# A selective scan on four engines: the identity loaded by itself, Softplus in one visit, group norm, the experts' norm and a halved third step joined in

## The chip, the cores and the metric

One Trainium2 chip, all 8 cores, one launch. Each core takes one of 4 images (64 channels, 32 x 32) and shares it with one other: the two compute the same until the last attention, where each takes half of the queries. The metric is device time of the slowest core in microseconds, the median of several executions.

## The reference, cut to what matters

```python
# twice: a block with a selective scan in four directions (K=4, D_INNER=128, N=16)
xn = _ln(x, ln1_w, ln1_b, 1e-06); xc, z = jnp.split(xn @ in_proj_w.T, 2, axis=-1)
xc = jax.nn.silu(depthwise_conv3x3(xc) + conv_b)
xs = jnp.stack([x_row, x_col, x_row[..., ::-1], x_col[..., ::-1]], axis=1)
dts, Bs, Cs = jnp.split(jnp.einsum('bkdl,kcd->bkcl', xs, x_proj_w), [DT_RANK, DT_RANK + D_STATE], axis=2)
delta = jax.nn.softplus(jnp.einsum('bkrl,kdr->bkdl', dts, dt_proj_w) + dt_proj_b[None, :, :, None])
# along L = 1024: h = exp(dt * A) * h + dt * b * u;  y = sum(h * c)
y = _ln(sum of the four directions, out_norm_w, out_norm_b, 1e-05) * jax.nn.silu(z)
x = x + y @ out_proj_w.T
# then
x = x + involution3x3(_gn(x))               # hid = relu(w_reduce x + b); 9 maps = w_span hid + b_span
t = t + attention(_ln_t(t))                 # 1024 tokens
t = t + experts(_ln_t(t))                   # 8 experts, top 2; its own layer norm (eps 1e-5) of _ln_t(t)
t = t + additive_attention(_ln_t(t)); t = t + lattice_ffn(_ln_t(t))
```

## The kernel before

Everything stays in SBUF and PSUM but for the rows of B and C, which go out to memory and come back broadcast to 64 partitions. The order of every engine's instructions is written by hand, and semaphores join them.

**Start of a layer.** Norm, projection, convolution, Silu; `u_row` is the input of the scan, `u_col` its transpose. TensorE makes the time steps of the first direction in P_m and the first projection in P_b, ScalarE takes Softplus of the steps, VectorE forms du = delta * u, TensorE turns it (`turn_du`, L1554 on), which needs the identity. The identity lies in the one large load of all late weights (L464), for which TensorE waits (L1578) in layer 0.

**The scan.** 32 pairs of states in 4 directions of 8 pairs (`MS`), each pair in two halves `dh` of 64 channels: 64 scans of 128 x 1024 on VectorE (L1132). An even pair (`TURNED`) gets its drive du * b over TensorE: ScalarE scales the turned du in 16 pieces (`scale_du`, L798), TensorE turns them back into P_m or P_b (`turn_drive`, L1566). An odd pair gets it from GpSimd (`drive`, L582), which multiplies du by the row of B loaded by SP. ScalarE computes the decays (`decay_of`, L821). Results are multiplied by C: of even pairs by GpSimd (`times_c`, L599), of odd ones by VectorE out of P_c (L1141), where TensorE has spread C; of pairs 11, 19 and 27 (`SHARED_PAIRS`) GpSimd does one of the two products (`half_times_c`, L590). TensorE adds up (`add_up`, L1450). One step of the loop handles an even pair j and the odd one behind it.

**The other three time steps.** In step 0 TensorE makes them from `u_row` and `u_col`, in P_c, P_y and P_c. ScalarE copies two of them out with the bias (`take_step`, L757), VectorE the last (L1151). Softplus of them is taken later, one each in steps 2, 8 and 16 (`softplus_of`, L772 to L778), between two loads of ScalarE's tables. The second projection (the rows of B and C for `u_col`) follows in P_y; ScalarE copies it out in step 0. ScalarE scales all 16 pieces for pair 2.

**SP's queue.** `load_rows(i)` loads row i (`ROW_LOADS`, 35 per layer) into one of three slots, behind the use of row i - 3. `store_rows(c)` stores the rows of B and C, the second time behind load 3. Between row loads stand the copies that spread the steps and du of the next direction (`spread_steps`, `spread_du`, `upper_steps`, `upper_du`, L493 to L513). GpSimd waits for the latter before the first odd pair of a direction.

**Group norm and taps (L919 on).** TensorE folds the experts' bias (16 matmuls of one column, `fold_bias`) around the small matmuls of the norm; GpSimd prepares the weights of the 9 maps (L654 to L658). TensorE makes a map, VectorE multiplies it by the shifted image (L1304), GpSimd adds three pairs of the nine results, and TensorE sums the six that are left (L1760).

**The experts' choice.** `norm_*` of the tokens, the logits (`top_pe`), then a chain of 15 small steps on VectorE (`top_choose`, `top_weights`). The experts' own norm, of the normed tokens, runs beside it as a whole norm: centering and mean on TensorE, square and root on ScalarE, two products on VectorE. `keep_warm(n)` is n matmuls of 256 columns whose result is not used.

## Time and profile before

| | us |
|---|---|
| runs of the kernel | 672.07, 672.75, 684.27; median 672.75 |
| the profiled execution | 673.58 |
| its span, slowest core (7) | 671.8 |
| other cores | 667.8 to 671.3 |

Times in the rows are from the span's start, on core 7. PE is TensorE, ACT ScalarE, DVE VectorE, POOL GpSimd, SP the engine that issues the transfers. A float32 matmul stands in the rows as two passes. "idle before <- releaser" names what ended a wait. The first layer's scans run from 36.6 to 222, the second's from 254.8 to 441.5, the group norm and the taps to 472, the experts' choice from 515 to 532.

### The profile page before, as it was taken

The page shows a single profiled execution, that of the slowest core. Times are in us where ns is not written, and L with a number is a line of the kernel's source. Part 1 is how long each engine was busy: PE and PEld are TensorE (multiplying, and loading weights), DVE is VectorE, ACT ScalarE, POOL GpSimd, SP SyncE. Part 2 cuts the span into 40 slices and gives each one's busy share as a digit, 9 for nine tenths or more (in the row PEclk, how much of TensorE's full clock was granted, in tenths as well). Part 3 has the DMA queues.
Part 4 walks back from the last instruction along what each step waited for, and adds up shares of the span by engine and source line. Part 5 has one row for each costly group of instructions (what it writes and reads, how often), then busy time and mean ns, then how long its engine had stood idle before and what let it go on. Part 6 is the DMA issues. An engine that isn't in the chain of part 4 may idle for free.

```text
span 671.8 us, 7613 instructions; the slowest of 8 cores (667.8 to 671.8 us)
## 1 busy us (share of the span) xinstructions
PE 545.0 (81%) x2611; PEld 286.7 (43%) x2611; DVE 528.7 (79%) x553; ACT 509.4 (76%) x903; POOL 392.6 (58%) x194
## 2 busy tenths in 40 slices
PE   8877587768869886878767787899699998888986
PEld 3543343435333242434332443335397733433464
DVE  3689998998999576999899899954542655789755
ACT  5799898797994489888989889531366654999952
POOL 2789989889898068998989988924132000000000
PEclk9899887887889999887899788998989799999999
DMA  8755844826632005566483573200000050000000
GB/s 253 251 125 111 191 122 119 192 79 156 145 95 62 1 0 123 116 168 128 108 196 103 137 177 94 64 1 0 0 1 1 19 141 0 1 1 1 1 1 9
DMA packets 16663, 58.65 MB, mean 87 GB/s; under 512 B 3144, under 2 KB 3656, under 8 KB 16368
## 3 DMA queue, kind: packets, MB, share of 16 engines
q1 hardware_dynamic: 16624, 58.15, 35.3%
q8 instruction: 21, 0.34, 0.2%
q14 instruction: 18, 0.15, 0.1%
HBM read 47.49 MB, written 1.21 MB: 72 GB/s over the span
## 4 chain that ended last, share of the span: by engine, by line
PE 25%; ACT 24%; DVE 7%; issue 3%; POOL 2%; DMA 1%; SPq 0%; DVEq 0%; ACTq 0%; POOLq 0%
ACT fourth L798 8%; PE P_y L1450 3%; PE P_m L1566 2%; PE P_b L1566 2%; PE P_y L1806 2%; ACT P_b L821 2%; ACT delta L1010 2%; ACT soft L1010 2%; ACT P_m L821 2%; ACT spare L1010 2%; ACT fourth L1010 1%; PE P_b L1833 1%; PE P_m L1797 1%; DVE state L1132 1%; PE P_c L1833 1%
## 5 line engine op out<-in xcount | busy, mean ns | idle before, releaser
L798 ACT ACTIVATE fourth<-padded,b_turned 128x128 f32<-128x128 f32 x480 | 147.7, 389 | 16.5 <-PE P_b L1566 16.4
L599 POOL TENSOR_TENSOR prod<-prod,spare 128x1024 f32<-128x1024 f32 x42 | 98.3, 2360 | 9.1 <-DVE prod L1132 9.0
L1566 PE MATMUL P_m<-shared_weights,fourth 128*128 128x128 f32 x256 | 45.9, 337 | 64.1 <-ACT fourth L798 64.0
L1450 PE MATMUL P_y<-state,shared_weights 128*64 128x512 f32 x288 | 78.9, 669 | 12.2 <-DVE state L1141 6.7
L1132 DVE TENSOR_TENSOR_SCAN prod<-spare,P_m 128x1024 f32<-128x1024 f32 x32 | 73.0, 2283 | 14.5 <-ACT spare L821 14.0
L1132 DVE TENSOR_TENSOR_SCAN state<-P_m,fourth 128x1024 f32<-128x1024 f32 x32 | 72.9, 2277 | 9.6 <-issue 4.3
L1566 PEld LDWEIGHTS P_m<-shared_weights,fourth 128*128 128x128 f32 x256 | 36.3, 172 | 90.7 <-ACT fourth L798 86.0
L1132 DVE TENSOR_TENSOR_SCAN prod<-spare,P_b 128x1024 f32<-128x1024 f32 x32 | 72.3, 2261 | 0.0
L1450 PE MATMUL P_y<-prod,shared_weights 128*64 128x512 f32 x288 | 69.3, 598 | 0.0
L1132 DVE TENSOR_TENSOR_SCAN state<-P_b,nrm 128x1024 f32<-128x1024 f32 x30 | 68.2, 2273 | 0.0
L1141 DVE TENSOR_TENSOR state<-state,P_c 128x1024 f32<-128x1024 f32 (+1 forms) x60 | 67.8, 1168 | 0.0
L599 POOL TENSOR_TENSOR prod<-prod,fourth 128x1024 f32<-128x1024 f32 x22 | 51.4, 2357 | 6.7 <-DVE prod L1132 6.6
L582 POOL TENSOR_TENSOR fourth<-soft,spare 128x1024 f32<-128x1024 f32 x20 | 47.4, 2371 | 5.0 <-issue 2.0
L582 POOL TENSOR_TENSOR nrm<-soft,spare 128x1024 f32<-128x1024 f32 x20 | 47.3, 2367 | 2.1 <-DMA soft<-soft 2.1
L1566 PE MATMUL P_b<-shared_weights,fourth 128*128 128x128 f32 x256 | 46.6, 343 | 1.0 <-DVE state L1132 0.9
L821 ACT ACTIVATE P_m<-lqhk,A_neg 128x1024 f32<-128x1024 f32 x32 | 35.6, 1111 | 11.8 <-DVE prod L1132 11.7
L692 ACT ACTIVATE spare<-P_m 128x256 f32<-128x256 f32 (+2 forms) x16 | 6.5, 411 | 47.4 <-PE P_m L1704 27.1
L1566 PEld LDWEIGHTS P_b<-shared_weights,fourth 128*128 128x128 f32 x256 | 40.9, 182 | 2.2 <-DVE state L1132 2.0
L821 ACT ACTIVATE spare<-delta,A_neg 128x1024 f32<-128x1024 f32 x34 | 38.7, 1138 | 2.1 <-DVE prod L1132 2.1
L1450 PEld LDWEIGHTS P_y<-state,shared_weights 128*64 128x64 f32 x288 | 19.9, 154 | 47.3 <-issue 37.2
L1450 PEld LDWEIGHTS P_y<-prod,shared_weights 128*64 128x64 f32 x288 | 20.5, 138 | 41.7 <-issue 41.0
L821 ACT ACTIVATE spare<-lqhk,A_neg 128x1024 f32<-128x1024 f32 x32 | 36.6, 1143 | 0.0
(347 smaller groups left out, 1136.5 us busy)
## 6 DMA issues: line engine op xcount, KB each, us to landing
spare<-bc_store SPq DMA_DIRECT2D x94, 256.0 KB, 4.8
fourth<-bc_store SPq DMA_DIRECT2D x46, 256.0 KB, 4.5
soft<-soft SPq DMA_DIRECT2D x18, 256.0 KB, 5.5
shared_weights<-in_shared_w SPq DMA_DIRECT2D x1, 3892.0 KB, 24.8
lqhk<-delta SPq DMA_DIRECT2D x12, 256.0 KB, 6.1
delta<-gate_store SPq DMA_DIRECT2D x4, 512.0 KB, 9.9
delta<-delta SPq DMA_DIRECT2D x6, 256.0 KB, 6.9
delta<-in_pick_w SPq DMA_DIRECT2D x1, 1024.0 KB, 11.2
```

Of the source, the lines that this page charges most:

```text
L582: nc.gpsimd.tensor_tensor(drives_of[dh], (du_high if dh else du_low)[:, kk % 2, :], slots[load % 3], ALU.mult).then_inc(drive_out.sem, 1)
L599: last = nc.gpsimd.tensor_tensor(place(pair, dh), place(pair, dh), slots[load % 3], ALU.mult)
L798: last = nc.scalar.activation(to, du, ACT.Identity, scale=b_turned[:, kk // 2, n:n + 1])
L821: nc.scalar.activation((kept_decays if kept else spread_decays)[dh], step_high[:, kk, :] if dh else step_low[:, kk % 2, :], ACT.Exp, scale ...
L1010: nc.scalar.activation(sums[g % 4][:, :, 0:N], sums[g % 4][:, :, 0:N], ACT.Tanh).then_inc(pair_tanh.sem, 1)
L1132: nc.vector.tensor_tensor_scan(place(pair, dh)[:, back], decay[:, back], drive[:, back], 0.0, ALU.mult, ALU.add).then_inc(scanned.sem, 1)
L1141: return nc.vector.tensor_tensor(to, to, P_c[:, part], ALU.mult)
L1450: return nc.tensor.matmul(out[:, part], lhsT, rhs[:, part], start=start, stop=stop)
L1566: last = nc.tensor.transpose((P_m, P_b)[dh][:, b * 128:b * 128 + 128], turned_drive[:, dh, b * 128:b * 128 + 128], sw("ident"))
L1797: last = nc.tensor.transpose(P_m[:, j * 128:j * 128 + 128], expd[:, n % 2, j * 128:j * 128 + 128], sw("ident"))
L1806: last = nc.tensor.matmul(P_y[:, n * 128:n * 128 + 128], g_one[:, j, :], expd_T[:, n % 2, j * 128:j * 128 + 128], start=j == 0, stop=j == ...
L1833: last = nc.tensor.matmul((P_b, P_c)[r][:, halves[h]], w[:, (2 * e + r) * 128:(2 * e + r + 1) * 128], x_parts[:, h, :], start=i == 0, stop ...
```

## The change

Loads: the identity's 128 columns come by themselves before the scan (`turn_in`). The other late weights (7,656 columns) come in 16 parts of 479, one behind each of row loads 4 to 19 of layer 0; the select table follows row load 20. `store_rows(1)` moves behind load 7.

Time steps: the three go through PSUM straight into Softplus (`take_step`), with one pair of table loads in step 0. The decays of pair 2 come ahead. The third step is made in two halves, the second behind VectorE's late pieces; two matmuls of zeros stand ahead of it. VectorE scales the late half of pair 2 (`scale_late(2)`) as it did that of pair 0, and its addition goes. The second projection moves behind the turns for pair 2 into P_c, its copies into step 2, and `second_part(1)` behind GpSimd's step 2.

Group norm: the weights of the maps are made by VectorE, ahead of its part of the norm. `keep_warm` stands where bias folds did; nine of these move behind the first two score matmuls. Taps: GpSimd adds four pairs, TensorE sums five results, one of them ahead of the last map.

Experts' norm: the normed tokens have mean 0 and variance v / (v + 1e-5), so its root is taken from the variance v that is there: 1 / sqrt(1.00001 v + 1e-10) (`expert_root`), and multiplied by the centered tokens. The second norm's matmuls go; four `keep_warm` matmuls take their place.

Flags, sizes and the new constant `eps10` are left out below.

```diff
 HID = C // 4
-TAP_PAIRS = 3
+TAP_PAIRS = 4
...
+EPS = 1e-5
...
 SCAN_COLS = SHARED["ident"][0]
+TURN_COLS = SHARED["center2"][0]
+LATE_LOADS = 16
+LATE_COLS = -(-(SHARED_COLS - TURN_COLS) // LATE_LOADS)
...
 du_mm, du_act = flag("du_mm", KD + 1), flag("du_act", KD)
-scaled, scaled_half, drive_turned = flag("scaled", PAIRS // 2), flag("scaled_half", 2), flag("drive_turned", PAIRS)
+scaled, scaled_half, drive_turned = flag("scaled", PAIRS // 2), flag("scaled_half", 3), flag("drive_turned", PAIRS)
...
     sp.dma_start(LW[0][:], layer_w[0]).then_inc(layer_in[0].sem, 16)
+    sp.dma_start(SW[:, SCAN_COLS:TURN_COLS], shared_w[:, SCAN_COLS:TURN_COLS]).then_inc(turn_in.sem, 16)
...
-    sp.dma_start(pick[:], select_w).then_inc(late_in.sem, 16)
-    sp.dma_start(SW[:, SCAN_COLS:], shared_w[:, SCAN_COLS:]).then_inc(late_in.sem, 16)
...
         store_rows(0)
-        for i in range(4):
+        for i in range(LOADS):
             load_rows(i)
-        store_rows(1)
-        for i in range(4, LOADS):
-            load_rows(i)
+            if t == 0 and 4 <= i < 4 + LATE_LOADS:
+                at = TURN_COLS + (i - 4) * LATE_COLS
+                late = slice(at, min(at + LATE_COLS, SHARED_COLS))
+                sp.dma_start(SW[:, late], shared_w[:, late]).then_inc(late_in.sem, 16)
+            if t == 0 and i == 4 + LATE_LOADS:
+                sp.dma_start(pick[:], select_w).then_inc(late_in.sem, 16)
+            if i == 7:
+                store_rows(1)
...
                 drive(j + 3, 1)
-            if j == 0:
-                pool.wait_ge(drive_out.sem, drive_out.at(t, 4))
+            if j == 2:
+                pool.wait_ge(drive_out.sem, drive_out.at(t, 6))
...
     nc.gpsimd.memset(ones, 1.0).then_inc(cleared.sem, 1)
-    pool.wait_ge(late_in.sem, late_in.at())
-    pool.wait_ge(c_mm.sem, c_mm.at(LAYERS - 1))
-    pool.wait_ge(on_out.sem, on_out.at(LAYERS - 1))
-    nc.gpsimd.tensor_copy(span_parts, sw("span")).then_inc(weights_ready.sem, 1)
-    pool.wait_ge(weights_ready.sem, SPAN_ONE)
-    for g in (1, 3):
-        rows = slice(32 * g, 32 * g + 32)
-        last = nc.gpsimd.tensor_tensor(span_parts[rows], sw("span")[rows], span_parts[rows], ALU.subtract)
-    last.then_inc(weights_ready.sem, 1)
...
             act.wait_ge(dt_mm.sem, dt_mm.at(t, kk + 2))
-            nc.scalar.activation(delta[:, kk, :], (P_y, P_c)[kk % 2][:], ACT.Identity,
-                                 bias=lw(t, "dt_b", ORDER[kk], 1)).then_inc(soft_in.sem, 1)
+            nc.scalar.activation(delta[:, kk, :], (P_c if kk == 1 else P_y)[:], ACT.Softplus,
+                                 bias=lw(t, "dt_b", ORDER[kk], 1)).then_inc(delta_out.sem, 1)
...
         nc.scalar.preload_act_table_set("natural_log_exp_and_others")
-        def softplus_of(kk):
-            nc.scalar.preload_act_table_set("softplus")
-            if kk + 1 < KD:
-                act.wait_ge(soft_in.sem, soft_in.at(t, kk))
-            else:
-                act.wait_ge(soft_last.sem, soft_last.at(t))
-            nc.scalar.activation(delta[:, kk, :], delta[:, kk, :], ACT.Softplus).then_inc(delta_out.sem, 1)
-            nc.scalar.preload_act_table_set("natural_log_exp_and_others")
...
         decay_of(0, 1)
-        act.wait_ge(scaled_half.sem, scaled_half.at(t))
+        act.wait_ge(scaled_half.sem, scaled_half.at(t, 2))
...
+        decay_of(2, 0)
+        decay_of(1, 1)
+        decay_of(2, 1)
+        nc.scalar.preload_act_table_set("softplus")
         take_step(1)
-        decay_of(1, 1)
...
-        scale_du(first + 2, 0, 2 * TB).then_inc(scaled.sem, 1)
-        decay_of(2, 0)
-        decay_of(2, 1)
-        act.wait_ge(proj_mm.sem, proj_mm.at(t))
-        nc.scalar.copy(parts[0:64, 1, :], P_y[0:64]).then_inc(part_col.sem, 1)
-        act.wait_ge(bc_written.sem, bc_written.at(t, 16))
-        act.wait_ge(part_two.sem, part_two.at(t, 1))
-        nc.scalar.copy(bc_rows[:], P_y[64:128]).then_inc(bc_copied.sem, 1)
+        scale_du(first + 2, 0, TB).then_inc(scaled.sem, 1)
+        take_step(3)
+        nc.scalar.preload_act_table_set("natural_log_exp_and_others")
...
             decay_of(j + 1, 0)
+            if j == 2:
+                act.wait_ge(proj_mm.sem, proj_mm.at(t))
+                nc.scalar.copy(parts[0:64, 1, :], P_c[0:64]).then_inc(part_col.sem, 1)
+            if j == 2:
+                decay_of(j + 1, 1)
...
-            decay_of(j + 1, 1)
+            if j != 2:
+                decay_of(j + 1, 1)
+            if j == 2:
+                act.wait_ge(bc_written.sem, bc_written.at(t, 16))
+                act.wait_ge(part_two.sem, part_two.at(t, 1))
+                nc.scalar.copy(bc_rows[:], P_c[64:128]).then_inc(bc_copied.sem, 1)
...
                 nc.scalar.copy(ysum[:], P_y[:]).then_inc(y_out.sem, 1)
-            if j == 2:
-                softplus_of(1)
-            if j in (MS, 2 * MS):
-                softplus_of(j // MS + 1)
             if j == 4:
-                act.wait_ge(late_in.sem, late_in.at())
+                act.wait_ge(turn_in.sem, 16)
...
     norm_act(n_ffn, "eps5")
-    square(n_expert.cen, n_expert.sq, n_expert.turn, P_m, sq, n_expert.pieces, n_expert.banks)
-    top_exp_act(top_expert, E2)
-    inverse_root(n_expert.var, n_expert.rs, n_expert.turn, "eps5", P_b, rs, n_expert.pieces, n_expert.banks)
-    act.wait_ge(n_expert.out.sem, n_expert.out.at(n_expert.turn))
+    for h, part in enumerate(n_ffn.pieces):
+        nc.scalar.activation(expert_root[:, part], P_b[:, n_ffn.banks[h]], ACT.Ln, scale=1 + EPS,
+                             bias=sw("eps10")).then_inc(expert_rs.sem, 1)
+        act.wait_ge(expert_rs.sem, 2 * h + 1)
+        nc.scalar.activation(expert_root[:, part], expert_root[:, part], ACT.Exp,
+                             scale=-0.5).then_inc(expert_rs.sem, 1)
+    act.wait_ge(expert_out.sem, expert_out.at())
...
+    top_exp_act(top_expert, E2)
...
             dve.wait_ge(drive_turned.sem, drive_turned.at(t - 1))
-        late_du = P_y[:, HALF:].rearrange("p (b h d) -> p h b d", h=2, d=DH)
-        for h in range(2):
-            to = turned_drive[:, h, HALF:].rearrange("p (b q d) -> p q b d", q=2, d=DH)
-            for q in range(2):
-                n = TB // 2 * 2 * NS + q * MS
-                by = b_turned[:, 0, n:n + (TB // 2 - 1) * 2 * NS + 1:2 * NS]
-                last = nc.vector.tensor_tensor(to[:, q], late_du[:, h], by.unsqueeze(2).broadcast_to(
-                    [128, TB // 2, DH]), ALU.mult)
-            last.then_inc(scaled_half.sem, 1)
+        def scale_late(m):
+            late_du = P_y[:, HALF:].rearrange("p (b h d) -> p h b d", h=2, d=DH)
+            for h in range(2):
+                to = turned_drive[:, h, HALF:].rearrange("p (b q d) -> p q b d", q=2, d=DH)
+                for q in range(2):
+                    n = TB // 2 * 2 * NS + q * MS + m
+                    by = b_turned[:, 0, n:n + (TB // 2 - 1) * 2 * NS + 1:2 * NS]
+                    last = nc.vector.tensor_tensor(to[:, q], late_du[:, h], by.unsqueeze(2).broadcast_to(
+                        [128, TB // 2, DH]), ALU.mult)
+                if m == 0:
+                    last.then_inc(scaled_half.sem, 1)
+            if m:
+                last.then_inc(scaled_half.sem, 1)
+        scale_late(0)
...
-            dve.wait_ge(exp_out.sem, n + 1)
+            dve.wait_ge(exp_out.sem, n + 2 if n % UNITS == 3 else n + 1)
...
                 scan(back, first + j, dh)
-            scan(back, first + j + 1, 0)
             if j == 0:
-                dve.wait_ge(dt_mm.sem, dt_mm.at(t))
-                nc.vector.tensor_scalar(delta[:, KD - 1, :], P_c[:], lw(t, "dt_b", ORDER[KD - 1], 1), None,
-                                        ALU.add).then_inc(soft_last.sem, 1)
-            scan(back, first + j + 1, 1)
+                dve.wait_ge(du_act.sem, du_act.at(t, 1))
+                dve.wait_ge(drive_turned.sem, nth_unit(2 * first + 1))
+                scale_late(2)
+            for dh in range(2):
+                scan(back, first + j + 1, dh)
...
         step(11, nc.vector.tensor_tensor(w_out[3], w, per_token(7, f, n), ALU.mult))
-        if first_norm:
-            norm_piece(n_expert, normed2, 0)
...
-        if first_norm:
-            norm_piece(n_expert, normed2, 1)
...
     dve.wait_ge(late_in.sem, late_in.at())
+    dve.wait_ge(c_mm.sem, c_mm.at(LAYERS - 1))
+    nc.vector.tensor_copy(span_parts, sw("span")).then_inc(weights_ready.sem, 1)
+    dve.wait_ge(weights_ready.sem, SPAN_ONE)
+    for g in (1, 3):
+        rows = slice(32 * g, 32 * g + 32)
+        last = nc.vector.tensor_tensor(span_parts[rows], sw("span")[rows], span_parts[rows], ALU.subtract)
+    last.then_inc(weights_ready.sem, 1)
...
     norm_dve(n_ffn, normed)
+    for h, part in enumerate(n_ffn.pieces):
+        dve.wait_ge(expert_rs.sem, 2 * h + 2)
+        nc.vector.tensor_tensor(normed2[:, part], P_m[:, n_ffn.banks[h]], expert_root[:, part],
+                                ALU.mult).then_inc(expert_out.sem, 1)
...
-        dve.wait_ge(n_expert.out.sem, n_expert.out.at(n_expert.turn))
+        dve.wait_ge(expert_out.sem, expert_out.at())
...
             for part in parts:
-                last = half((P_y, P_c)[kk % 2], W_dt[:, t, ORDER[kk] * DI:(ORDER[kk] + 1) * DI],
+                last = half(P_c if kk == 1 else P_y, W_dt[:, t, ORDER[kk] * DI:(ORDER[kk] + 1) * DI],
...
             pe.wait_ge(prep_out[1].sem, 2)
-            pe.wait_ge(late_in.sem, late_in.at())
+            pe.wait_ge(turn_in.sem, 16)
...
         turn_drive(first, 0)
-        pe.wait_ge(scaled_half.sem, scaled_half.at(t))
+        pe.wait_ge(scaled_half.sem, scaled_half.at(t, 2))
...
-        time_steps(2).then_inc(dt_mm.sem, 1)
-        pe.wait_ge(soft_in.sem, soft_in.at(t, 1))
-        time_steps(3).then_inc(dt_mm.sem, 1)
-        pe.wait_ge(soft_in.sem, soft_in.at(t, 2))
-        product(P_y, lw(t, "xproj", 128, 128), u_col[:]).then_inc(proj_mm.sem, 1)
-        pe.wait_ge(soft_last.sem, soft_last.at(t))
+        for _ in range(2):
+            nc.tensor.matmul(P_y[0:DH, halves[0]], zeros[:], SW[:, 0:HALF], start=True, stop=True)
+        time_steps(2, halves[:1])
+        pe.wait_ge(scaled_half.sem, scaled_half.at(t))
+        time_steps(2, halves[1:]).then_inc(dt_mm.sem, 1)
+        pe.wait_ge(delta_out.sem, delta_out.at(t, 3))
...
+        pe.wait_ge(delta_out.sem, delta_out.at(t, 4))
+        time_steps(3).then_inc(dt_mm.sem, 1)
...
                 turn_drive(pair + 2, dh)
-            if j == 0:
-                pe.wait_ge(part_col.sem, part_col.at(t))
-                pe.wait_ge(bc_copied.sem, bc_copied.at(t))
...
                 turn_du(kk + 1, P_c, range(TB))
+            if j == 0:
+                product(P_c, lw(t, "xproj", 128, 128), u_col[:]).then_inc(proj_mm.sem, 1)
+                pe.wait_ge(delta_out.sem, delta_out.at(t))
...
                 pe.wait_ge(du_act.sem, du_act.at(t, kk + 2))
+            if j == 0:
+                pe.wait_ge(part_col.sem, part_col.at(t))
+                pe.wait_ge(bc_copied.sem, bc_copied.at(t))
...
         if t + 1 == LAYERS:
+            pe.wait_ge(late_in.sem, late_in.at())
...
                 last.then_inc(f.tr.sem, 1)
-    fold_bias(7, 10)
-    pe.wait_ge(cleared.sem, ONES)
-    nc.tensor.matmul(P_m[:, 0:HALF], sw("b_reduce"), ones, start=True, stop=False)
+    keep_warm(1)
...
-    fold_bias(10, 14)
+    pe.wait_ge(cleared.sem, ONES)
+    nc.tensor.matmul(P_m[:, 0:HALF], sw("b_reduce"), ones, start=True, stop=False)
+    keep_warm(1)
...
-    fold_bias(14, 2 * E2).then_inc(fold_mm.sem, 1)
+    keep_warm(2)
...
         nc.tensor.matmul(P_y[:, 0:HALF], sw("ident"), tapped[i], start=i == 0,
-                         stop=i == TAPS - 1).then_inc(tap_sum.sem, 1)
-    for tap in range(TAPS):
+                         stop=i == 2 * TAP_PAIRS - 2).then_inc(tap_sum.sem, 1)
+    for tap in range(TAPS - 1):
         kernel_map(tap)
-    for i in (0, 2, 6, 7, 4, 8):
-        sum_taps(i, (tap_out.sem, i + 1) if i >= 2 * TAP_PAIRS else (tap_pair.sem, i // 2 + 1))
+    sum_taps(0, (tap_pair.sem, 1))
+    kernel_map(TAPS - 1)
+    for i in (2, 4, 8, 6):
+        sum_taps(i, (tap_out.sem, TAPS) if i == TAPS - 1 else (tap_pair.sem, i // 2 + 1))
...
     scores(1)
+    fold_bias(7, 2 * E2).then_inc(fold_mm.sem, 1)
...
     top_pe(top_expert, normed, E2, "Wr")
-    norm_pe(n_expert, normed, n_ffn.out, 1, turn=n_ffn.turn)
+    keep_warm(4)
...
```

## Rows read from the trace of the kernel before

**Rows 1.** Busy time by stage: stretch, length, PE, PEld, DVE, ACT, POOL, clock, DMA share, GB/s

```profile
36.60:224.00 187.40, 144.04 (x618) 69.88 (x616) 176.07 (x96) 157.62 (x324) 165.54 (x72) 0.89 0.51 123
...
254.80:441.00 186.20, 142.49 (x609) 69.44 (x608) 175.46 (x95) 158.68 (x324) 168.58 (x74) 0.90 0.54 126
```

**Rows 2.** Waits of DVE in 36 to 224: us in total, times, longest

```profile
DVE prod L1132 <- ACT spare L821: 7.5, 4, 2.2
...
DVE state L1132 <- ACT P_m L821: 1.8, 2, 1.1
```

**Rows 3.** Waits of DVE in 254 to 441

```profile
DVE prod L1132 <- ACT spare L821: 6.5, 4, 2.2
DVE state L1132 <- issue: 4.3, 1, 4.3
```

**Rows 4.** Timeline of ACT: start, length, line, operation, count [idle before]

```profile
24.84 1.27 ACT L766 ACTIVATE delta<-P_m,layer_weights 128x512 f32<-128x512 f32 x2
...
42.13 1.10 ACT L757 ACTIVATE delta<-P_y,layer_weights 128x1024 f32<-128x1024 f32 x1
43.13 4.78 ACT L798 ACTIVATE fourth<-padded,b_turned 128x128 f32<-128x128 f32 x16
...
60.79 1.28 ACT L772 ACT_TABLE_LOAD   x1
62.08 1.06 ACT L777 ACTIVATE delta<-delta 128x1024 f32<-128x1024 f32 x1
...
451.93 0.20 ACT L922 ACTIVATION_READ_ACCUMULATOR X<-P_b 64x1 f32 x1
```

**Rows 5.** Timeline of DVE

```profile
33.10 1.42 DVE L1116 TENSOR_TENSOR fourth<-P_y,b_turned 128x256 f32<-128x256 f32 x4 [4.79 <-PE P_y L1559]
...
43.29 1.26 DVE L1151 TENSOR_SCALAR delta<-P_c,layer_weights 128x1024 f32<-128x1024 f32 x1
...
46.66 2.32 DVE L1141 TENSOR_TENSOR state<-state,P_c 128x1024 f32<-128x1024 f32 x2
49.16 2.29 DVE L1132 TENSOR_TENSOR_SCAN prod<-spare,P_m 128x1024 f32<-128x1024 f32 x1 [0.18 <-PE P_m L1566]
...
449.42 0.69 DVE L1175 TENSOR_TENSOR nrm<-nrm,spare 128x512 f32<-128x512 f32 x1 [0.55 <-ACT spare L700]
...
528.43 0.22 DVE L1246 TENSOR_TENSOR padded<-b_turned,w_bf 128x64 f32<-128x64 f32 x1
```

**Rows 6.** Timeline of POOL in layer 0's scan stage

```profile
38.62 2.35 POOL L582 TENSOR_TENSOR fourth<-soft,spare 128x1024 f32<-128x1024 f32 x1 [1.95 <-issue]
...
85.08 2.36 POOL L582 TENSOR_TENSOR nrm<-soft,fourth 128x1024 f32<-128x1024 f32 x1 [1.32 <-DMA soft<-soft]
...
107.79 2.37 POOL L582 TENSOR_TENSOR nrm<-soft,spare 128x1024 f32<-128x1024 f32 x1
```

**Rows 7.** Timeline of PE

```profile
31.12 1.94 PE L1559 MATMUL P_y<-shared_weights,soft 128*128 128x128 f32 x8 [2.38 <-issue]
...
109.70 3.06 PE L1450 MATMUL P_y<-state,shared_weights 128*64 128x512 f32 x8
...
453.03 0.38 PE L1738 MATMUL P_m<-col,shared_weights 128*128 128x1 f32 x2
...
457.11 2.07 PE L1745 MATMUL P_m<-padded,shared_weights 128*128 128x512 f32 x2 [0.45 <-DVE padded L1294]
...
465.05 4.45 PE L1760 MATMUL P_y<-soft,shared_weights 128*128 128x512 f32 x10
...
526.30 3.81 PE L1461 MATMUL P_y<-shared_weights 128*128 128x256 f32 x12
```

**Rows 8.** DMA issues over the span: count, KB of one, median us to landing

```profile
spare<-bc_store SPq DMA_DIRECT2D x94, 256.0 KB, 4.8
...
shared_weights<-in_shared_w SPq DMA_DIRECT2D x1, 3892.0 KB, 24.8
```

**Rows 9.** Stage table, columns as in rows 1

```profile
454.00:456.00 2.00, 2.00 (x10) 1.97 (x10) 0.00 (x0) 0.80 (x3) 1.94 (x2) 0.50 0.00 0
```

19 lines of the change are left out of this document (10 added, 9 removed).

## Prediction

> **What bounds the kernel now.** I read first the busy time by stage. In the two scan stages VectorE works 176.1 of 187.4 us and 175.5 of 186.2, GpSimd 165.5 and 168.6, ScalarE 157.6 and 158.7 [rows 1]. VectorE sets the pace there and GpSimd is close behind. All that can be won in a scan stage is VectorE's idle time, 11.3 and 10.7 us. Then its waits: 7.5 + 1.8 us behind ScalarE in layer 0 and 6.5 in layer 1 [rows 2, 3]; 4.3 more at the start of layer 1 have another cause (below). The two short stages, group norm with the taps and the choice of experts, are chains of small steps. There each step counts that the next one waits for.
>
> The profiled execution took 673.58 us for a span of 671.8; the median of the runs shown is 672.75. I sum against the former and take the same difference off the median.
>
> **Softplus in one visit, per layer.** Removed on ScalarE: two Identity copies of 1.10, and three passes inside the scan, each a table load, a Softplus and a table load, 3.65 us from one start to the next [rows 4]. Added: three Softplus out of PSUM and one pair of loads. Such a Softplus isn't in the trace at 1,024 columns: below by the Identity, 1.10, above by the two half ones, 1.27 [rows 4]; I take 1.1, the same tile from the same memory. So 13.1 us become 5.9. Half of the scaling for pair 2 (8 of 16 pieces, 4.78 us together [rows 4], so 2.4) moves to VectorE, four instructions of the kind that took 1.42, and VectorE's own 1.26 addition goes [rows 5]: 9.6 us less for ScalarE, 0.2 more for VectorE.
>
> What it is worth: ScalarE's waits for VectorE are slack, so only VectorE's waits of rows 2 and 3 count. They stand at the first pair after each removed pass (at most 2.2 each), and at pair 3. Not all go. At pairs 11, 19 and 27 GpSimd takes one product from VectorE; its chain (two products, a drive, the half product, then TensorE's sum, 3.06 at a low clock [rows 6, 7]) ends some 15 us after the first scan of the pair ahead, where VectorE by itself would ask for it after 14.3 (four scans of 2.2, one product of 1.1, two scans [rows 5]). So about 1 us of wait stays or comes, twice per layer, under the name of GpSimd or TensorE. Of rows 2 and 3 I give the removed passes 7.5 us in layer 0 and 5.5 in layer 1, and count 7.5 - 2.8 = 4.7 and 5.5 - 2.5 = 3, before the costs below.
>
> New: TensorE now does the second projection and the sum of pair 1 after the turns for pair 2, and both results leave P_c only in step 2. The sum ends about 0.6 late for pair 3's first scan, the copies of P_c about 0.2 late for pair 3's product: 0.5 in each layer. The two zero matmuls (2.1 us) lie in TensorE's wait for VectorE's late half and cost nothing.
>
> **The start of layer 0.** TensorE begins to turn du at 31.12 after 2.38 idle; the late load, the last one issued at the start, took 24.8 us and was what it waited for [rows 7, 8]. With the identity by itself, the turn can start where that idle time began, at 28.75. ScalarE and the first scan follow by 2.4. What is late next: GpSimd's first drive, at 38.62 [rows 6], which waits for the row that goes out to memory and back, a chain from 28.3 that doesn't move. VectorE's four late pieces (1.42) lie in that gap. Pair 1's first scan goes from 41.08 to about 40.5 (39.4 to 41); without the addition behind it, pair 2's (49.16 [rows 5]) comes two scans and two products later, 4.4 + 2.3 + waits of 0.3, at 47.5: 1.6 earlier (0.8 to 2.2). ScalarE's new order (two decays, load, two Softplus, eight pieces, then TensorE's turn) ends at 47 to 47.8, the same instant.
>
> In layer 1 the same wait for the row stands in front of pair 1's scan (4.3 us [rows 3]). The four pieces hide in it, and the 1.26 addition behind it goes: 1.1.
>
> **The late parts.** 3,892 KB less 64 for the identity in 16 parts is 239 KB each, one behind each of row loads 4 to 19 of layer 0, issued by SP (0.6 us each) in front of later loads and of the copies of steps and du. One at the old load's rate (3,892 KB in 24.8 us beside others [rows 8]) is 1.5 us of the DMA engines at most; the old load shared them, so I take 1.0. A row load has slack: it is issued three loads ahead, and GpSimd needs some 9.3 us for the two in between, against 1.1 + 4.8 to land [rows 8]. The upper half of du has none: GpSimd already waits 1.32 us for it at 85.08 [rows 6]. Two parts stand in that chain: 1 to 3 us later, 2 as I take it. VectorE asks for that drive about 3 us after it now ends, but it comes 3.1 us earlier itself, so I count 1.2 us in layer 0 (0 to 2.5). If GpSimd's cover were gone, each part would cost its 1.0 to 1.5 directly.
>
> Layer 0: 1.6 + 4.7 - 0.5 - 1.2 = 4.6. Layer 1: 1.1 + 3 - 0.5 = 3.6. The other moves here (second_part behind step 2, store_rows behind load 7, the copy of bc_rows in step 2) have 5 us or more until they are asked for, and the store no longer holds back load 4, which gives GpSimd 0.8.
>
> **Group norm.** The mean's matmul starts at 453.03 [rows 7], behind three fold matmuls and the bias, where ScalarE had its input ready at 452.13 [rows 4]; the variance's is 0.6 late in the same way. But the span weights, made on GpSimd so far beside all this, now stand on VectorE between its last product of the layer (done at 450.11 [rows 5]) and the negated mean: one copy and two subtractions of 1,152 columns. VectorE has no such rows; by its 1,024-column product (1.13 [rows 5]) the subtractions are 1.3 each at most, the copy 0.6 to 1.3 (I take 1.1): 3.7 (3.0 to 3.9). VectorE is free at 453.8, where the mean was there at 453.35 and would now be at 452.5. So of the 1.5 us that TensorE's order wins, 1.2 go back: 0.3 (0 to 1.0). Further, the granted clock was 0.5 from 454 to 456 [rows 9] and on to 460, and the reduce matmul took 2.07 for two passes [rows 7], 1.03 at the higher level. Full matmuls stand now where one-column ones did; by half a chance for 1.0 I take 0.5.
>
> **Taps.** The sums on TensorE after the last map are six, of which the first five took 4.45 [rows 7], and VectorE's addition waits for them. Now one is done ahead of the last map and four are left: 0.9 and a little, 1.0 (0.5 to 1.7). GpSimd's fourth pair (1.3) ends before its sum is due, as that comes last.
>
> **Experts' norm.** Removed: four matmuls of TensorE ahead of the warm-keeping ones, and two pieces of the norm in VectorE's chain. That chain ended at 528.65 [rows 5], but six warm-keeping matmuls (twelve passes) ran from 526.30 for 3.81 [rows 7] and held the transposes until 529.95. Four new matmuls take the norm's place; at the low clock they last as long as it did and 0.5 is won, at the high one 1.7. I take 0.9. ScalarE's table load for Gelu comes off the chain with it. The late bias folds lie in a wait of TensorE before the first turn of the attention: nothing, up to 1 us of gain or loss by the clock.
>
> **Sum.** 4.6 + 3.6 + 0.8 + 1.0 + 0.9 = 10.9, so 673.58 becomes 662.7 and the median 661.8.
>
> **A rule weighed.** The loads of ScalarE's tables: behind the load at 60.79 (1.28) the Softplus starts at 62.08 [rows 4], so a switch costs 1.29. The Trainium skill (ScalarE: Activation LUTs, "What ACT_TABLE_LOAD costs") puts a drain of about 1.38 us on top, 2.66 for every switch. By that rule the four switches saved per layer would be worth more to ScalarE, but that is slack, while the one that now stands between the decays and the first Softplus would push pair 2 back by 1.4 in layer 0 and 0.5 in layer 1: 663.7 instead of 661.8. The row shows no drain, and I go by it.
>
> **Rivals.** (a) GpSimd becomes the bound: it worked 165.5 of 187.4, and with 9.3 us of VectorE's waits gone the stage would be 178. For: its drives end only 3 us ahead of their scans, and the late parts strike it first. Against: its own idle time in the stage is 21.9 us. Then 4 us of the scan gains go: 6.9 less, 665.9. (b) More is won: the du chain isn't late, the shared pairs cost nothing new, the clock stays high. 1.2 + 2.5 + 0.5 + 0.8 on top: 15.9 less, 656.9. For: where the new matmuls stand, the low clock lasted only some 7 us. Against: GpSimd's chain at pair 11. (c) Slower: the late parts hold up every row load. It decides once a part delays a landing by over 3.4 us, the row's slack; then GpSimd loses about 1.6 us with each of the 16 parts, 26 us against 11 won: 688. Against: the DMA engines were busy only 0.51 of that stage [rows 1]. (d) The identity isn't what the first turn waited for, and the start gains nothing: 1.6 less, 663.4.
>
> **How the numbers follow.** (forecast) 0.46, (a) 0.22, (b) 0.20, (c) 0.04, (d) 0.04, and 0.04 for something unseen on either side. The range reaches half through (b) and all of (a): 657 to 668.5. A measurement of this kernel can tell about 2% from no change, which is 13.5 us: below 659.3. That is (b) and the edge of the forecast, 0.25; slower by 2%, over 686.2, is (c) and a little, 0.05; within, 0.70.
>
> **What would show it.** After: the first turn of du near 28.8 and no wait of 2.4 there; pair 2's first scan near 47.5; ScalarE with one pair of loads in 40 to 50 and none until the layer's end; VectorE's waits behind ScalarE down to about 2 us a layer and new ones behind GpSimd's or TensorE's pair 11; GpSimd's wait for the upper half of du over 2 us; layer 0's scans ending near 217, 5 us early; the first Gelu 11 us before its time now. It would be wrong if VectorE's idle time in the scan stages stays above 9 us each, or if the negated mean comes later than 3.5 us after the last product.

## The result, and the profile after

The changed kernel took 670.14 us (median of 8 runs, 666.78 to 672.05) beside 672.75 before: a ratio of 0.9957, 95% interval 0.9939 to 0.9975. The gain is 2.6 us where 10.9 were forecast, and the time lies 1.6 above the range. The profiled execution took 670.5 us. Its cores differ more than those of before (667.8 to 671.8); span and granted clock of three of them:

```profile
core 0: 660.6 us, clock 0.937
core 1: 668.5 us, clock 0.918
...
core 7: 662.4 us, clock 0.930
```

The time is that of the slowest core, core 1 here; in other runs it was another core. So beside the median this text uses the core mean: the mean of the eight spans, over a kernel's runs. Ratios and core means, but not medians, leave out the executions in which the cores of one die ran longer at a lower granted clock. The core mean fell from 668.2 (17 runs of the kernel before, from the rounds of the first four experiments) to 664.3 (8 runs): 3.9 us. The slowest core lay 2.6 above it before and 3.2 after. The rows below are core 7's, the core whose rows stand ahead of the prediction. They flatter the change: core 7 went from 671.8 to 662.4 here, the mean of the cores in the same two executions from 670.4 to 663.8, and the former execution lay 2.2 above its kernel's core mean. Where it matters, the mean over the cores of the profiled execution is given. Core 7's TensorE, GpSimd and VectorE at the start (columns here and below: start, length, engine, line, operation, tiles, count, idle time before and what ended it):

```profile
28.07 1.07 PE L1571 MATMUL P_y<-shared_weights,soft 128*128 128x128 f32 x8
...
31.03 1.07 PE L1578 MATMUL P_m<-shared_weights,fourth 128*128 128x128 f32 x8 [1.02 <-ACT fourth L788]
```

```profile
36.54 2.36 POOL L592 TENSOR_TENSOR fourth<-soft,spare 128x1024 f32<-128x1024 f32 x1 [1.42 <-issue]
```

```profile
47.04 2.29 DVE L1138 TENSOR_TENSOR_SCAN prod<-spare,P_m 128x1024 f32<-128x1024 f32 x1 [1.19 <-PE P_m L1578]
```

The first turn of du starts at 28.07 with no wait, where it was 31.12 behind 2.38 idle [rows 7]. It also takes 1.07 where it took 1.94, as does the first turn for the scans (31.03; before it took 1.91): without the idle time TensorE stayed at the higher of its two clock levels (the granted clock from 31 to 34 us was 0.50 before and is 1.00 now). GpSimd's first drive, which was not to move, comes at 36.54 instead of 38.62 [rows 6]; but that is core 7, and over the cores it moved from 37.8 to 37.5, 0.3 us. The first scan moves from 36.0 to 33.0 (means over the cores, from the timeline of VectorE). Pair 2's is at 47.04, behind 1.19 us of wait for TensorE. That looks like the 47.5 forecast, but over the cores it went from 48.7 to 48.4 only, with 1.6 us of wait: of the 3.0 us won at the first scan, 0.3 are left at pair 2.

Then the waits. First VectorE's in layer 0's scans (us in total, times, longest), then in layer 1's:

```profile
DVE prod L1138 <- ACT spare L811: 4.0, 5, 1.4
DVE prod L1138 <- PE P_m L1578: 2.8, 2, 1.6
DVE state L1138 <- PE P_y L1462: 2.4, 2, 2.2
```

```profile
DVE prod L1138 <- ACT spare L811: 3.8, 3, 1.7
```

Behind ScalarE it waits 4.0 and 3.8 us instead of 7.5 and 6.5 [rows 2, 3]. These figures are not alike, as the wait for the first decay or turn, at the first scan of a layer, has nothing to do with Softplus. It was in both figures of before, 2.06 in layer 0 and 1.73 in layer 1; in layer 0 this is the line:

```profile
36.58 2.29 DVE L1132 TENSOR_TENSOR_SCAN prod<-spare,P_m 128x1024 f32<-128x1024 f32 x1 [2.06 <-ACT spare L821]
```

After, it stands under TensorE's name in layer 0 (1.6 of the 2.8) and in the 3.8 of layer 1 (1.75). Without it ScalarE's waits went from 5.4 to 4.0 and from 4.8 to 2.0. New is the 1.2 behind TensorE at pair 2. Now GpSimd at the two changes of direction in layer 0 (its drives for pairs 9 and 17), and SyncE's queue ahead of the second one (copies and loads as issued; L526 are the late parts, L507 and L518 the lower and upper copies of du):

```profile
85.34 2.38 POOL L592 TENSOR_TENSOR nrm<-soft,fourth 128x1024 f32<-128x1024 f32 x1 [3.85 <-DMA soft<-soft]
...
127.53 2.36 POOL L592 TENSOR_TENSOR fourth<-soft,fourth 128x1024 f32<-128x1024 f32 x1 [2.64 <-issue]
133.32 2.34 POOL L592 TENSOR_TENSOR nrm<-soft,fourth 128x1024 f32<-128x1024 f32 x1 [3.43 <-DMA soft<-soft]
```

```profile
115.68 1.09 SPq L488 DMA_DIRECT2D fourth<-bc_store  x2
116.81 0.57 SPq L526 DMA_DIRECT2D shared_weights<-in_shared_w  x1
117.49 1.38 SPq L507 DMA_DIRECT2D soft<-soft  x2
121.68 0.46 SPq L512 DMA_DIRECT2D delta<-delta  x1
122.19 1.35 SPq L488 DMA_DIRECT2D spare<-bc_store  x2
123.59 0.57 SPq L526 DMA_DIRECT2D shared_weights<-in_shared_w  x1
127.42 0.48 SPq L518 DMA_DIRECT2D soft<-soft  x1
```

The upper half of du lands at 85.34, behind 3.85 us of wait, where the wait was 1.32 [rows 6]. That is the 2 us and more of the prediction. But the same stands again at 133.32, with another 2.64 one drive earlier: three parts lie in SyncE's queue ahead of these copies and between them (one at 116.81, one at 123.59, one ahead of the steps' copies). The prediction's sum had one such place. The stage table of core 7 (stretch, length, PE, PEld, DVE, ACT, POOL, clock, DMA share, GB/s) for the two scan stages and for 115 to 160:

```profile
32.20:217.40 185.20, 141.86 (x608) 68.58 (x607) 174.09 (x96) 150.05 (x311) 168.08 (x73) 0.90 0.65 150
252.30:432.60 180.30, 141.51 (x607) 68.92 (x607) 173.83 (x96) 149.77 (x310) 168.50 (x74) 0.91 0.55 130
115.00:160.00 45.00, 32.95 (x130) 17.14 (x130) 39.30 (x21) 35.67 (x81) 38.93 (x18) 0.77 0.72 166
```

VectorE is busy 174.1 and 173.8 us in the two stages, but layer 0's takes 185.2 and layer 1's 180.3. In 115 to 160, VectorE works 39.3 of 45 us and TensorE's clock is at 0.77. From first to last scan, the mean over the cores went from 183.2 to 185.5 us in layer 0 and from 183.6 to 180.9 in layer 1. So layer 0 lost 2.3 where 3.0 were to be won (4.6 less the 1.6 of the start). The first Gelu is at 523.06, before at 532.01:

```profile
523.06 0.69 ACT L980 ACTIVATE soft<-P_b,b1g 128x512 f32<-128x512 f32 x1 [0.36 <-PE P_c L1854]
```

### The profile page after: what moved, and what is told of

The parts are those of the page before. It is cut to its first block, busy times and chain, and to the rows that moved or that the text cites. A ratio compares the mean times of both kernels' runs of the same rounds, so it can differ in the third digit from the quotient of the medians.

```text
span 668.5 us, 7628 instructions; the slowest of 8 cores (660.6 to 668.5 us)
## 1 busy us (share of the span) xinstructions
PE 552.2 (83%) x2621; PEld 285.8 (43%) x2621; DVE 531.7 (80%) x562; ACT 489.8 (73%) x873; POOL 388.2 (58%) x192
## 3 DMA queue, kind: packets, MB, share of 16 engines
HBM read 47.49 MB, written 1.21 MB: 73 GB/s over the span
## 4 chain that ended last, share of the span: by engine, by line
PE 27%; ACT 23%; DVE 8%; issue 2%; POOL 2%; DVEq 0%; ACTq 0%; POOLq 0%
ACT fourth L788 8%; PE P_y L1462 5%; PE P_m L1578 3%; DVE prod L1138 3%; PE P_b L1578 2%; PE P_y L1826 2%; ACT P_m L811 2%; ACT delta L1009 2%; ACT P_b L811 2%; ACT soft L1009 2%; ACT spare L1009 2%; ACT fourth L1009 1%; PE P_b L1854 1%; PE P_y L1473 1%; PE P_m L1817 1%
## 5 line engine op out<-in xcount | busy, mean ns | idle before, releaser
L788 ACT ACTIVATE fourth<-padded,b_turned 128x128 f32<-128x128 f32 x464 | 142.9, 388 | 11.0 <-PE P_b L1578 11.0
L1462 PE MATMUL P_y<-state,shared_weights 128*64 128x512 f32 x288 | 80.4, 680 | 12.5 <-POOL state L600 5.8
L1462 PEld LDWEIGHTS P_y<-state,shared_weights 128*64 128x64 f32 x288 | 20.1, 154 | 48.4 <-issue 38.2
L1578 PEld LDWEIGHTS P_b<-shared_weights,fourth 128*128 128x128 f32 x256 | 39.5, 177 | 2.4 <-DVE state L1138 2.3
```

The lines of the kernel that those rows point to most:

```text
L788: last = nc.scalar.activation(to, du, ACT.Identity, scale=b_turned[:, kk // 2, n:n + 1])
L1462: return nc.tensor.matmul(out[:, part], lhsT, rhs[:, part], start=start, stop=stop)
L1578: last = nc.tensor.transpose((P_m, P_b)[dh][:, b * 128:b * 128 + 128], turned_drive[:, dh, b * 128:b * 128 + 128], sw("ident"))
```

## The experiments

Theory A: the 16 late parts, in SyncE's queue ahead of the copies of du and steps, hold up GpSimd and by it layer 0's scans. Its rival, theory B: the new order of ScalarE and TensorE costs what is missing. Twelve kernels were run. Each is compared with the kernel before, run on the same chip in the same rounds (medians 671.99 to 672.39). The core mean of the kernel before was 668.2, 667.8 and 667.7 in the three groups of rounds (the first four experiments, the next four, the last four), so a difference of half a microsecond between groups means nothing. The results:

```
kernel                                     median us  ratio to before, 95%       core mean
changed kernel                               670.14   0.9957 (0.9939 to 0.9975)    664.3
late weights behind layer 0's loads          663.77   0.9865 (0.9840 to 0.9890)    658.7
late weights at the start, as before         665.78   0.9896 (0.9873 to 0.9919)    661.3
kernel before, 16 parts                      673.26   1.0019 (0.9994 to 1.0044)    668.6
kernel before, late weights behind           668.91   0.9939 (0.9915 to 0.9963)    664.6
ten parts, away from the copies              664.86   0.9867 (0.9846 to 0.9888)    658.7
six parts, at the copies                     667.95   0.9931 (0.9910 to 0.9952)    662.8
16 parts of 8 KB                             663.08   0.9860 (0.9847 to 0.9873)    658.5
scans alone, late weights behind             664.86   0.9886 (0.9872 to 0.9900)    661.4
three parts, second change of direction      665.52   0.9912 (0.9890 to 0.9933)    660.6
three parts, first change of direction       663.79   0.9871 (0.9850 to 0.9891)    659.4
a Softplus behind the scaled pieces          671.83   1.0000 (0.9988 to 1.0012)    668.6
span weights on GpSimd                       665.06   0.9903 (0.9878 to 0.9927)    660.5
```

### Four places for the late weights

The changed kernel, with all of it behind layer 0's row loads:

```diff
                 for i in range(LOADS):
                     load_rows(i)
-                    if t == 0 and 4 <= i < 4 + LATE_LOADS:
...
-                        sp.dma_start(SW[:, late], shared_w[:, late]).then_inc(late_in.sem, 16)
-                    if t == 0 and i == 4 + LATE_LOADS:
-                        sp.dma_start(pick[:], select_w).then_inc(late_in.sem, 16)
...
+                if t == 0:
+                    sp.dma_start(SW[:, TURN_COLS:], shared_w[:, TURN_COLS:]).then_inc(late_in.sem, 16)
+                    sp.dma_start(pick[:], select_w).then_inc(late_in.sem, 16)
```

> The changed kernel with its 16 late parts and the pick load taken out from between the row loads of layer 0 and issued in one load behind the last of them, where SyncE has nothing else to issue for 48 us. Theory A (the parts, ahead of the copies of du and steps, hold up GpSimd and so the layer-0 scans): GpSimd's waits for DMA in layer 0 fall from 8.4 us to 3 or less, the scans of layer 0 take 182 us or less from first to last where they take 184 to 188 now, and the time falls by 3 to 5 us, to about 666. Theory B (the new order of ScalarE and TensorE in the scans costs what was lost; the parts are innocent): the time stays at 670, and the scans of layer 0 at 184 or more.

The changed kernel with one load at the start, as before (identity in it, so that the first turn waits for it; the parts between the row loads go, as above):

```diff
-            sp.dma_start(SW[:, SCAN_COLS:TURN_COLS], shared_w[:, SCAN_COLS:TURN_COLS]).then_inc(turn_in.sem, 16)
...
+            sp.dma_start(pick[:], select_w).then_inc(late_in.sem, 16)
+            sp.dma_start(SW[:, SCAN_COLS:], shared_w[:, SCAN_COLS:]).then_inc(late_in.sem, 16)
```

> The changed kernel with the late weights loaded as in the kernel before: one load of 3,892 KB at the start, identity among it, nothing late between the row loads. Theory A: the start is 3 us later again, but the layer-0 scans take 182 us or less from first to last, so about 668 to 669, GpSimd's DMA waits about 2 us. Theory B: the start is lost and nothing is won back, 673.

The kernel before, with only the loads of the changed one (the diff of the change ahead of the prediction, its part in `sync`, and TensorE's waits for `turn_in` and `late_in`):

> The kernel before with only the loads changed: identity by itself, the other late weights in 16 parts behind row loads 4 to 19 of layer 0. Theory A: the start wins 3 us, the parts cost 4 to 6 in the scans of layer 0: 673 to 676, no gain or slower. Theory B: the start is won and nothing is lost, 669.5 to 670.

The kernel before, with the loads of the first of these experiments:

> The kernel before with only the loads changed: identity by itself, the other late weights in one load behind the last row load of layer 0. Both theories expect the start alone to be won, 669.5 to 670; theory A expects it 4 us or more ahead of the same kernel with the 16 parts, theory B expects the two to be level.

Theory A held in all four, though its figures were too high: 666 and 668 to 669 expected for the first two, and 669.5 to 670 for the fourth, whose distance to the third (4 us or more) came out at 4.35. Nor did GpSimd's waits for transfers in layer 0 fall to 3 us: over the cores they were 8.5 with the parts and 5.3 without (4.2 before the change). The parts cost the new scans 5.6 us of core mean (664.3 against 658.7; 6.4 by the medians, from different rounds) and the old ones 4.0 (668.6 against 664.6). Theory B's 670 for the first and 673 for the second came out as 663.8 and 665.8. Of the loads alone, the kernel before gets nothing with the parts and 3.6 without. The first of the four is faster than both kernels of this case: 663.77. On its core 7, GpSimd's drives at the same two places, then the stretch 115 to 160; the line of the one load is core 6's:

```profile
82.56 2.35 POOL L589 TENSOR_TENSOR nrm<-soft,fourth 128x1024 f32<-128x1024 f32 x1 [1.47 <-DMA soft<-soft]
...
127.38 2.36 POOL L589 TENSOR_TENSOR nrm<-soft,fourth 128x1024 f32<-128x1024 f32 x1 [0.62 <-DMA soft<-soft]
```

```profile
115.00:160.00 45.00, 33.76 (x152) 17.58 (x152) 44.13 (x25) 37.93 (x84) 42.92 (x20) 0.89 0.62 143
```

```profile
shared_weights<-in_shared_w SPq DMA_DIRECT2D x1, 3828.0 KB, 18.7
```

The drives start 2.8 and 5.9 us earlier than with the parts. VectorE works 44.1 of the 45 us instead of 39.3, with the clock at 0.89 instead of 0.77. The whole load lands 18.7 us after its issue (19.5 on core 7), in a stretch in which SyncE issues nothing else for 45 us.

### Which parts, and bytes or issues

Ten parts stay in place, six go behind; then the complement:

```diff
-                    if t == 0 and 4 <= i < 4 + LATE_LOADS:
+                    if t == 0 and i in EARLY_PARTS:
```

with `EARLY_PARTS` (4, 5, 6, 10 to 15, 19), then (7, 8, 9, 16, 17, 18); the other parts are issued one behind the other, with the pick load, where the whole load was. And all 16 in place, but of 16 columns:

```diff
-                        at = TURN_COLS + (i - 4) * LATE_COLS
-                        late = slice(at, min(at + LATE_COLS, SHARED_COLS))
+                        at = TURN_COLS + (i - 4) * 16
+                        late = slice(at, at + 16)
```

> The changed kernel with ten of its 16 late parts where they were (behind row loads 4 to 6, 10 to 15 and 19), and the six that stood in front of or between the copies of steps and du (behind row loads 7, 8, 9, 16, 17, 18) issued behind the last row load of layer 0, with the pick load. Theory A1 (only a part in the chain from the new time steps to du's upper half costs, since that chain has no slack): all but 1 us of what the 16 parts cost comes back, 664 to 665. Theory A2 (the bytes cost wherever they go, as the DMA engines are shared with every row load): ten sixteenths of the cost stay, 667 to 668.

> The complement: only the six parts behind row loads 7, 8, 9, 16, 17 and 18 stay in front of or between the copies of steps and du; the other ten go behind the last row load of layer 0. Theory A1: nearly the whole cost of the 16 parts is there, 669 to 670, and GpSimd waits 7 us or more for the copies of du in layer 0. Theory A2: six sixteenths of it, 665.5 to 666.5.

> The changed kernel with its 16 parts in their places cut to 16 columns each (8 KB instead of 239 KB), and the rest with the pick load in one load behind the last row load of layer 0. It tells issuing from bytes. If the bytes of the parts delay what is queued behind them: 664 to 665, as with all parts behind. If SyncE's 0.6 us for each issue ahead of the next load or copy is what costs: 668 to 670.

The ten cost nothing (658.7, as with none), the six 4.1 of the 5.6. That is theory A1 by kind and not A2, which had the ten cost 667 to 668; but the six's median, 667.95, lies between the ranges of the two (669 to 670 and 665.5 to 666.5). Parts of 8 KB in all 16 places cost nothing either (658.5). So it is the bytes ahead of a copy that has no slack, and not SyncE's time for issuing them. With the six, all eight cores took 183.7 to 185.4 us for layer 0's scans, with none 179.5 to 181.9. The remaining 1.5 us between six and sixteen are not explained: GpSimd's drives come only 0.5 and 1.2 us later with the sixteen than with the six. Where the upper half of du is waited for, the start of GpSimd's drive in us (mean of the cores, from its timeline):

```
                       pair 9   pair 17
no parts                 82.7     127.8
ten, away                82.5     128.0
sixteen of 8 KB          82.7     127.6
six, at the copies       85.6     133.0
all sixteen              86.1     134.2
```

Then three parts alone, `EARLY_PARTS` (16, 17, 18), and (7, 8, 9):

> Only the three late parts behind row loads 16, 17 and 18 stay in place (in front of or between the copies of steps 2 and du 2); the other thirteen and the pick load go behind the last row load of layer 0. The six parts in both chains cost some 4 us. Theory 2 (the second chain carries it: in the trace GpSimd waits for the row and then for du's upper half, 2.6 and 3.4 us, at 125 to 133, and VectorE idles 4 us more at pairs 14 to 21): 3 us or more over 663.8, so 666.5 to 667.5. Theory 1 (each chain costs alike, by my working 2 us of delay and 1.2 of time in each): 665.

> The counterpart: only the three parts behind row loads 7, 8 and 9 stay in place. Theory 2: under 1 us over 663.8. Theory 1: 665. The prediction's step (the upper half of du in this first chain, 1.2 us) also says 665.

Three parts at the second change cost 1.9 us of core mean, three at the first 0.7. The second looks the dearer, as theory 2 (the second place carries the cost) says, but its 3 us didn't come, and the difference of 1.2 us rests on six and three runs. The delay is alike: the drive for pair 9 comes at 86.1 with the three at the first change, 3.4 late, and that for pair 17 at 131.7 with the three at the second, 3.9 late. The 1.2 that the prediction had for the first was on the high side. Together the six cost 4.1, more than 1.9 and 0.7. That fits the slack between them: GpSimd waits for VectorE's product 3.7 us in layer 0 with no parts and 1.5 with six (mean over the cores, from the waits of GpSimd), so it may be that delay of the first place uses up what covers the second. Why the sum is exceeded by this much was not measured by itself.

### The scans by themselves

The late weights behind, the scans as changed, everything after layer 1's scans as before:

```diff
-TAP_PAIRS = 4
+TAP_PAIRS = 3
...
-n_attn, n_ffn, n_add = (Norm(turn, quarters) for turn in range(3))
+n_attn, n_ffn, n_expert, n_add = (Norm(turn, quarters) for turn in range(4))
...
+            nc.gpsimd.tensor_copy(span_parts, sw("span")).then_inc(weights_ready.sem, 1)
```

> Identity by itself and the late weights in one load behind layer 0's row loads, Softplus in one visit as in the changed kernel, but group norm, span weights, taps, bias folds and the experts' norm as in the kernel before. Against the same loads with the old scans it gives the scans' part by itself, against the same loads with everything changed the part of the short stages. My terms as predicted: short stages 2.7, so 666.5; scans 7.8 (without the start), so 661. Theory from the stages of the traces (short stages 2.9, scans 3.0): 666 to 667.

Against the same loads with old scans (664.6) the scans give 3.2 us, against everything changed (658.7) the short stages give 2.7. The medians fit the first (668.91 and 664.86) and give only 1.1 for the second (664.86 and 663.77), within what their intervals allow. So of the prediction's terms the short stages stood by the core mean and the scans didn't. Expected were 666.5 by the former and 661 by the latter; the median, 664.86, lies between. Where the idle time of VectorE is, ahead of which pair, in us (each figure is the sum over the timeline of VectorE in one profiled execution, mean of the cores):

```
pair                      0    1    2    3   4-7  8-9  10-13 14-19 20-21 22-31  sum
layer 0, before          1.9  0.1  0.2  1.2  1.8  0.8  1.9   0.2   2.3   0.5   10.9
  late weights behind    1.6  2.2  0.0  0.0  1.0  0.3  1.7   0.4   2.3   0.4   10.1
  and new scans          1.6  1.2  1.2  0.1  0.8  0.0  1.2   0.1   1.0   1.1    8.4
  changed kernel         1.6  1.1  1.6  0.1  0.8  0.4  1.7   2.2   3.3   0.7   13.4
layer 1, before          1.7  3.9  0.0  0.0  0.8  0.3  1.6   0.5   2.4   0.3   11.5
  late weights behind    1.7  3.1  0.0  0.0  0.3  0.1  2.0   0.6   2.2   1.0   11.0
  and new scans          1.7  2.1  0.3  0.3  1.0  0.3  1.2   0.2   1.1   0.4    8.6
```

The earlier start alone already took the waits at pairs 3 to 7 (3.0 to 1.0 in layer 0) and gave back 2.1 at pair 1, behind GpSimd. What the visit of Softplus then saved at pairs 10 to 21 (2.1 in layer 0, 2.3 in layer 1) came back in part at pair 2. There, on core 2 of the scans alone (ScalarE, TensorE, then VectorE):

```profile
39.62 1.28 ACT L830 ACT_TABLE_LOAD   x1
40.92 1.11 ACT L763 ACTIVATE delta<-P_c,layer_weights 128x1024 f32<-128x1024 f32 x1
...
42.93 2.44 ACT L794 ACTIVATE fourth<-padded,b_turned 128x128 f32<-128x128 f32 x8
```

```profile
42.08 1.22 PE L1457 MATMUL P_c<-parts,pick_bc 64*128 64x512 f32 x2 [2.21 <-ACT delta L763]
43.23 3.78 PE L1457 MATMUL P_y<-u_col,W_dt 128*128 128x512 f32 x4
46.80 1.44 PE L1573 MATMUL P_m<-shared_weights,fourth 128*128 128x128 f32 x8
```

```profile
48.35 2.29 DVE L1139 TENSOR_TENSOR_SCAN prod<-spare,P_m 128x1024 f32<-128x1024 f32 x1 [1.76 <-PE P_m L1573]
```

ScalarE's pieces for pair 2 are done at 45.37 (42.93 and 2.44). The turn that they are for starts at 46.80, as it stands behind the last time steps (43.23, 3.78 us at the lower clock level, 0.50), and VectorE waits 1.76 for it. The next kernel puts those time steps behind the turn:

```diff
                 take_step(1)
-                take_step(2)
...
                 scale_du(first + 2, 0, TB).then_inc(scaled.sem, 1)
+                take_step(2)
                 take_step(3)
```

and on TensorE `time_steps(3)` behind `turn_drive(2, 0)` and `(2, 1)`.

> Late weights behind the last row load of layer 0, and the second of the three Softplus put behind ScalarE's eight scaled pieces for pair 2, with TensorE's last time steps behind its turns for pair 2. VectorE waits 1.2 to 1.9 us there for that turn in layer 0 and 0.3 in layer 1. If the Softplus passes in front of the pieces set that wait: 1 to 1.5 us less, 662.5. If TensorE's own chain (zero matmuls, time steps 2, the spread for pair 1) sets it: 663.8 as before, or more.

The time is 671.83, 8 us more (9.9 by the core mean), and neither account fits. The wait at pair 2 did go (0.2 and 0.0 us), so what was moved had set it, and not the zero matmuls, the earlier time steps and the spread for pair 1, which stayed. In the rows above TensorE's last time steps held the turn by 1.4 us (45.37 to 46.80); what ScalarE's pass, moved as well, would be worth by itself is not known. But pair 3 got 5.8 in layer 0 and 4.7 in layer 1. ScalarE, then VectorE, on core 2:

```profile
50.45 1.11 ACT L754 ACTIVATE delta<-P_y,layer_weights 128x1024 f32<-128x1024 f32 x1 [5.69 <-PE P_y L1459]
```

```profile
46.12 2.28 DVE L1135 TENSOR_TENSOR_SCAN prod<-spare,P_m 128x1024 f32<-128x1024 f32 x1
...
55.78 2.29 DVE L1135 TENSOR_TENSOR_SCAN state<-P_m,fourth 128x1024 f32<-128x1024 f32 x1 [5.21 <-PE P_y L1459]
```

ScalarE waits 5.69 us for the last time steps, and with them the products of the first pairs come late to TensorE's sum, which pair 3's scan waits 5.21 for. On six of the eight cores TensorE's granted clock was low all through both stages too (0.77 and 0.79 on core 7, with 0.91 in the other order). But that is not where the time went: core 2, whose rows these are, had 0.88 and 0.92 and took 668.0 us, where the others took 667.8 to 672.0. So of these two orders the one with the wait at pair 2 is the cheaper.

### The span weights

```diff
-            nc.vector.tensor_copy(span_parts, sw("span")).then_inc(weights_ready.sem, 1)
+            nc.gpsimd.tensor_copy(span_parts, sw("span")).then_inc(weights_ready.sem, 1)
```

and so the two subtractions.

> Late weights behind the last row load of layer 0, and the span weights made on GpSimd again as in the kernel before; the rest as changed. If the 3.5 us that they take on VectorE hold up the negated mean, as in my working: it comes 0.9 to 1.2 us earlier, and so does everything behind it, 662.8. If they are hidden: 663.8.

First VectorE of the changed kernel, core 7, from its last product of the layer's norm:

```profile
442.81 0.69 DVE L1181 TENSOR_TENSOR nrm<-nrm,spare 128x512 f32<-128x512 f32 x1 [0.55 <-ACT spare L700]
443.42 0.75 DVE L1288 CAST pick_bc<-shared_weights 128x1152 fp32r<-128x1152 f32 x1
444.21 2.71 DVE L1292 TENSOR_TENSOR pick_bc<-shared_weights,pick_bc 32x1152 fp32r<-32x1152 f32 x2
446.95 0.16 DVE L1297 TENSOR_SCALAR col<-P_m 128x1 f32<-128x1 f32 x1
448.97 1.21 DVE L1302 TENSOR_SCALAR padded<-X,col 128x512 f32<-128x512 f32 x3 [1.86 <-ACT col L924]
```

The same on core 3 with the span weights on GpSimd (VectorE, then GpSimd):

```profile
442.64 0.16 DVE L1297 TENSOR_SCALAR col<-P_m 128x1 f32<-128x1 f32 x1 [2.59 <-PE P_m L1754]
444.86 2.78 DVE L1302 TENSOR_SCALAR padded<-X,col 128x512 f32<-128x512 f32 x3 [2.07 <-ACT col L931]
```

```profile
441.43 5.26 POOL L665 TENSOR_TENSOR pick_bc<-shared_weights,pick_bc 32x1152 fp32r<-32x1152 f32 x2
```

The negated mean does come 2.59 us behind the product instead of 3.45, but the 662.8 expected for it did not come. The framed image that follows, one instruction of 128x512 and two small ones for its edges, takes 2.78 us instead of 1.21: the first of them takes 2.11 instead of 0.55, beside GpSimd's subtractions, and the small ones 0.3 each as ever. From the negated mean to the sum over the taps' input (`parts`), the medians of the cores are 6.9 us instead of 5.0, and from the last scan to the end 229.2 instead of 227.1 (the means 228.6 and 227.7). The core mean over the runs is 1.8 us more, the medians 1.3 with intervals that overlap. So the 3.5 us on VectorE do hold up the mean by 0.86, and are worth about 1 us net of it, as they keep GpSimd out of the framed image's way; what is beyond that in the core mean has no row here.

## Why the prediction was wrong, step by step

By the core mean, the gain of 3.9 us is 3.6 (start) + 3.2 (scans) - 5.6 (late parts) + 2.7 (short stages); the forecast was 1.6 + 7.8 - 1.2 + 2.7 = 10.9. Two terms missed by about as much, the parts by 4.4 and the scans by 4.6, and the start made up for 2.0 of it. The start's term was measured with the old scans; with the new ones it is 2.6 (661.3 against 658.7).

- **The late parts: mis-sized, and what put the time outside the range.** "The upper half of du has none" was right, and so was 2 us of delay for GpSimd in that place (2.8 between the two kernels on core 7). The step "Two parts stand in that chain ... so I count 1.2 us in layer 0" failed. Three parts stand in it, it comes again at the next change of direction within the same 16 loads (5.9 us of delay there), and when it does the slack against VectorE is used up. It cost 5.6, of which 4.1 with the six parts at the two places alone. With that single term at nothing, the kernel takes 663.8, inside the range, though there too the scans' shortfall is hidden in part by the start's surplus, which is luck.
- **Rival (c)**, that the parts hold up every row load, is refuted: ten parts beside row loads cost nothing. **Rival (b)**, 15.9 us won, is far off even without the parts (9.4 by the core mean). **Rival (a)**, at 665.9 with "the late parts strike it first", named what took the gain, GpSimd late for VectorE, but priced it 4 us and saw it as a lack of GpSimd's time, not of the copies.
- **The start** was put too low: 1.6 forecast, 3.6 measured on the kernel before. Its working was right as far as it went: with the old scans and the late weights behind, pair 2's first scan came 1.6 us earlier over the cores (48.7 to 47.1), behind a first drive of GpSimd that moved little (37.8 to 36.8). What failed is that it stopped at pair 2: pair 3's first scan came 2.8 earlier (54.3 to 51.5), as its wait went too, and that wait had been given to the Softplus passes. Rival (d) is refuted.
- **The scans** were put too high: 7.8 forecast, 3.2 measured. "Of rows 2 and 3 I give the removed passes 7.5 us in layer 0 and 5.5 in layer 1" failed: the 7.5 us of rows 2 hold 2.06 and the 6.5 of rows 3 hold 1.73 at the first pair, which no Softplus causes, where the prediction says that all stand behind a removed pass or at pair 3 (it left out 1.0 us in layer 1 and nothing in layer 0). And the waits at pairs 3 to 7 hung on the start and went with it, so that start and scans overlap. What stood: ScalarE has one pair of table loads, and a wait of about 1 us stays at pairs 12 and 20, behind the shared ones; that GpSimd's share of the products causes it was argued and not tested. Missing was the wait at pair 2 for the turn behind the last time steps (1.2 to 1.9 us in layer 0). The prediction's own sign of being wrong showed: VectorE is idle 13.4 us in layer 0's scans, above the 9 that it named.
- **The table load**: on core 2 of the scans alone, ScalarE's load starts at 39.62 and the Softplus at 40.92, 1.30 us later (shown above). The Trainium skill (ScalarE: Activation LUTs, "What ACT_TABLE_LOAD costs") puts a drain on top; the trace shows none here either, and the row's price stood.
- **The short stages** stood, 2.7 for 2.7. From the last scan to the end it was 230.4 before and 227.4 after (medians of the cores). By the run medians they are worth 1.1 only, with intervals that allow 2.7. Taps: 10.6 became 9.7. From there to the first Gelu: 61.6 became 60.9, of 0.9 forecast. Group norm, 0.8 forecast, was 0.9: nothing at the mean (3.45 us after the product, as before, against the 0.3 forecast), all of it at the framed image, which GpSimd no longer holds up (1.9 to 1.2, mean of the cores), and the reduce. The framed image was not in the prediction, so that the group norm's sum came out is in part luck.

## What to carry to other kernels

Before a large load is cut up and put between others, list the transfers of that queue that an engine waits for without slack, each time they come; a part ahead of one of them costs, one beside a load with slack cost nothing here, and a stretch in which the queue is silent took the whole load without a cost that shows. Waits read from one execution overlap: what an earlier start and a shorter chain each remove may be the same wait, so the terms are counted in order, not side by side. When a kernel is timed by its slowest core, the mean of the cores tells a term of 2 us that the medians hardly show.

## What was not expected of the hardware

The first instruction of VectorE's framed image (128x512, one input in SBUF) took 2.11 us beside GpSimd's subtractions and 0.55 without them. It waits for GpSimd's end: in all five profiled kernels that make the span weights on GpSimd, on each of the eight cores, it began during the second subtraction and ended 0.28 to 0.29 us after that one's end, whether it took 0.71 or 2.13. The Trainium skill (SBUF — State Buffer, "Who interferes with whom") says that such an instruction of VectorE, in its faster mode, and GpSimd's exclude each other from a shared port for their whole length; these ends agree, and no run here tells whether it was that mode.

TensorE's first eight turning matmuls took 1.94 us on core 7 behind an idle time of 2.38, and 1.07 without it. Over the cores the first turn came 2.0 us earlier with the identity by itself (30.9 to 28.9), and the first scan 3.0. But an idle time like this one does not always cost clock: with the late weights at the start again, cores 0 and 6 took 1.07 for that turn behind 2.11 and 2.35 us of it.
